# Threshold search on route weights copied to 128 partitions, 15 candidates a round; orders remade

### What is the reference?

```python
x = x + _L0_conv_ref(_ln_c(x), L0_conv_W)          # a scale per image and channel
t = _to_tokens(x)
t = t + _L0_ffn_ref(_ln_t(t), ...)                 # 8 experts, the best 2 for each token
x = _from_tokens(t, x)
x = x + _L1_conv_ref(_ln_c(x), ...)                # binarized 5-tap convolutions
t = _to_tokens(x)
t = t + _L1_ffn_ref(_ln_t(t), ...)
x = _from_tokens(t, x)

def _L1_ffn_ref(x, attention_mask, wr, br, w1, b1, w2, b2):
    b, s, d = x.shape                               # s = 56 * 56 = 3136 tokens
    weights = (jnp.einsum('bsd,do->bso', x, wr) + br)[..., 0]
    k = max(1, int(CAPACITY * s))
    kk = k - 1 if k > 1 else 1                      # 1567
    _, idx = jax.lax.top_k(weights, k)
    sel_idx = idx[:, :kk]
    sel = jnp.take_along_axis(x, sel_idx[:, :, None], axis=1)
    h = jax.nn.gelu(jnp.einsum('bkd,dh->bkh', sel, w1) + b1)
    y = jnp.einsum('bkh,hd->bkd', h, w2) + b2
    y = y * jnp.take_along_axis(weights, sel_idx, axis=1)[..., None]
    return jnp.zeros_like(x).at[batch_idx, sel_idx].set(y) + x
```

### What does the change do?

- The route weights of a chunk are computed as one row on 32 partitions (32 equal columns of weights, 16 for each image), so that 128 partitions hold four segments of the tokens, two images and 16 candidates (15, as number 0 is not counted). One instruction compares a partition's 896 weights with its candidate and counts them. A matmul sums the four segments and gives every partition all counts of its image; there are eight rounds of four bits on the bit pattern of the float, and the separate step for the sign goes.
- Four of the 28 inverse roots are taken as exp(-0.5 ln v) on ScalarE with a Newton step on VectorE, the others stay on GpSimd. Sums and roots have a place each in place of a ring of four.
- The copies of expert weights are made in quarters (2 experts) where there were halves, each quarter with a semaphore of its own.
- The first transpositions get two more banks. The 51 matmuls on zeros go; eight stand at the start.
- The whole table of times, and with it every order, is a new one. A factor 1/3136 that drops out is no longer multiplied in.

```diff
+SEGS, SLOTS = 4, 2
+assert SEGS * SLOTS >= CHUNKS
+TRIES = P // SEGS // IMG
+DIGIT_BITS = 4
+assert 1 << DIGIT_BITS == TRIES
...
-SQ_RING, VS_RING, NT_RING, G_RING, TMP_RING = 2, 4, 3, 4, 3
+SQ_RING, NT_RING, G_RING, TMP_RING = 2, 3, 4, 3
 CW_RING = BCW_RING = 2
 POOL_ADDS = (0, 2, 4)
+IDLE_FIRST = 8
...
+    tried, of = p % TRIES, p // TRIES % IMG
+    column = np.arange(IMG * TRIES)
+    late["tried"] = np.maximum(tried, 1)
+    late["pick"] = (of[:, None] == column // TRIES) * (tried[:, None] == column % TRIES) * (tried[:, None] > 0) * 1.0
+    late["other"] = np.concatenate([(of[None, :] != np.arange(IMG)[:, None]) * -FAR, np.full((1, P), -FAR)])
+    late["image"] = np.concatenate([column[None, :] // TRIES == np.arange(IMG)[:, None], column[None, :] % TRIES == 0]) * 1.0
...
-FIRST_BITS, DIGIT_BITS = 4, 3
-DIGITS = [(31 - FIRST_BITS, FIRST_BITS)] + [(b, DIGIT_BITS) for b in range(31 - FIRST_BITS - DIGIT_BITS, -1, -DIGIT_BITS)]
-assert sum(n for _, n in DIGITS) == 31
+DIGITS = list(range(32 - DIGIT_BITS, -1, -DIGIT_BITS))
+NEVER = -3.4028234e38
+FAR = 1e6
...
-    "idle": {
...
-    },
...
-EARLY_T, EARLY_N, OUT_BANKS = ("T", "Z0", "Z1", "O0"), ("N", "O1"), ("T", "N", "Z0", "Z1")
-N_USERS = ("circ_z", "circ_vec", "glog", "cw_rows", "rlog", "sign_count", "digit_count", "mask_count", "ties")
-BANKS = ("T", "N", "Z0", "Z1", "O0", "O1")
+EARLY_T, EARLY_N, OUT_BANKS = ("T", "Z0", "Z1", "O0", "Z0b", "Z1b"), ("N", "O1"), ("T", "N", "Z0", "Z1")
+N_USERS = ("circ_z", "circ_vec", "glog", "cw_rows", "rlog", "digit_count", "border", "mask_count", "ties")
+BANKS = ("T", "N", "Z0", "Z1", "O0", "O1", "Z0b", "Z1b")
...
-                    k, h = piece
-                    n = place("cw_read", k)
+                    k, q = piece
+                    n, two = place("cw_read", k), slice(2 * q, 2 * q + 2)
                     sp.wait_ge(s_rowout[n % 2], 16 * (n // 2 + 1))
                     if n >= BCW_RING:
-                        done(sp, "down", *before(BCW_RING, "cw_read", k), 4 * h + 3)
+                        done(sp, "down", *before(BCW_RING, "cw_read", k), 2 * q + 1)
                     for i in range(2):
-                        rows = rows_out[k].rearrange("(e i) t -> i e t", i=2)[i, 4 * h:4 * h + 4, :]
-                        sp.dma_start(BCW[HALF[i], n % BCW_RING, 4 * h:4 * h + 4, :],
-                                     rows.unsqueeze(0).to_broadcast([C, 4, T])).then_inc(s_cast[n % 2][h], 16)
+                        rows = rows_out[k].rearrange("(e i) t -> i e t", i=2)[i, two, :]
+                        sp.dma_start(BCW[HALF[i], n % BCW_RING, two, :],
+                                     rows.unsqueeze(0).to_broadcast([C, 2, T])).then_inc(s_cast[n % 2][q], 16)
...
+                elif name == "guess":
+
+                    layer, k = piece
+                    act.wait_ge(s_vs, place("vsum", layer, k) + 1)
+                    act.activation(LN[:, k, :], VS[:, layer - 1, k, :], ACT.Ln).then_inc(s_log, 1)
+                    act.wait_ge(s_log, place("guess", layer, k) + 1)
+                    act.activation(RS[:, layer - 1, k, :], LN[:, k, :], ACT.Exp, scale=-0.5).then_inc(s_guess, 1)
...
+                elif name == "rlog_read":
+                    k, = piece
+                    rows = slice(32 * (k // SLOTS), 32 * (k // SLOTS) + 32)
+                    full(act, "rlog", k)
+                    act.activation(WR[rows, k % SLOTS, :], B["N"][rows, 0:T], ACT.Identity,
+                                   bias=col["br"][rows, 0:1]).then_inc(s_free["N"], 1)
...
+            for _ in range(IDLE_FIRST):
+                pe.matmul(B["O1"][:, 0:T], IDLE[:, 0:P], IDLE[:, :], start=True, stop=True)
...
-                    for j in range(TILES):
-                        last = pe.matmul(B["N"][0:TL, 2 * j:2 * j + 2], tile(XH4, k, j), col["route"], start=True, stop=True)
-                    last.then_inc(s_full["N"], 1)
-                elif name in ("sign_count", "mask_count"):
-
-                    turn(*stage)
-                    pe.wait_ge(s_cnt, 2 if name == "sign_count" else 4 + len(DIGITS))
-                    pe.matmul(B["N"][0:TL, 0:2], col["ones"][0:TL, :], CN[:, 0, :], start=True, stop=True).then_inc(s_full["N"], 1)
+                    q = k // SLOTS
+                    pe.matmul(B["N"][32 * q:32 * q + 32, 0:T], col["route"], chunk(XH4, k), start=True, stop=True).then_inc(s_full["N"], 1)
+                elif name == "columns":
+
+                    h, = piece
+                    done(pe, "rlog", LAST_ROUTED)
+                    turn(*stage)
+                    for b in range(TILES):
+                        last = pe.transpose(B["T"][0:TL, b * P:(b + 1) * P], WR[:, h, b * TL:(b + 1) * TL], ident)
+                    last.then_inc(s_full["T"], 1)
                 elif name == "digit_count":
 
                     d, = piece
-                    tries = (1 << DIGITS[d][1]) - 1
-                    turn(*stage)
-                    pe.wait_ge(s_short, 1)
-                    pe.matmul(B["N"][0:TL, 0:2 * tries], col["ones"][0:1, :], SHORT[:, 0:tries, :].rearrange("p c i -> p (c i)"),
-                              start=True, stop=False)
-                    pe.wait_ge(s_cnt, 2 + d + 1)
-                    pe.matmul(B["N"][0:TL, 0:2 * tries], col["ones"][0:TL, :], CN[:, 0:tries, :].rearrange("p c i -> p (c i)"),
-                              start=False, stop=True).then_inc(s_full["N"], 1)
+                    turn(*stage)
+                    near = B["N"][:, 0:IMG * TRIES]
+                    pe.matmul(near, col["other"][0:IMG + 1, :], col["image"][0:IMG + 1, :], start=True, stop=False)
+                    pe.wait_ge(s_cnt, d + 1)
+                    pe.matmul(near, CNT[:, 0:1].to_broadcast([P, P]), col["pick"], start=False, stop=True).then_inc(s_full["N"], 1)
+                elif name == "border":
+
+                    turn(*stage)
+                    pe.wait_ge(s_thr, 1)
+                    pe.transpose(B["N"][0:TL, 0:P], BASE[:, 0:1].bitcast(F32).to_broadcast([P, TL]), ident).then_inc(s_full["N"], 1)
...
+            def as_float(to, key):
+
+                link(dve.tensor_scalar(BASE[:, 2:3], key, 31, 0x7FFFFFFF, ALU.arith_shift_right, ALU.bitwise_and))
+                link(dve.tensor_tensor(BASE[:, 2:3], BASE[:, 2:3], key, ALU.bitwise_xor))
+                link(dve.tensor_scalar(to, BASE[:, 2:3], -1, None, ALU.bitwise_xor))
...
+                elif name == "newton":
+
+                    layer, k = piece
+                    y, v = RS[:, layer - 1, k, :], VS[:, layer - 1, k, :]
+                    dve.wait_ge(s_guess, place("guess", layer, k) + 1)
+                    link(dve.scalar_tensor_tensor(NW[:, :], y, -0.5, y, ALU.mult, ALU.mult))
+                    link(dve.tensor_tensor(NW[:, :], NW[:, :], v, ALU.mult))
+                    link(dve.scalar_tensor_tensor(y, NW[:, :], 1.5, y, ALU.add, ALU.mult))
...
-                elif name == "rlog_read":
-                    k, = piece
-                    full(dve, "rlog", k)
-                    wt = WT[:, :, k * TILES:(k + 1) * TILES]
-                    bank_read(dve.tensor_tensor(wt, B["N"][0:TL, 0:2 * TILES].rearrange("p (j i) -> p i j", i=2),
-                                                BR[:, 0:1].unsqueeze(1).to_broadcast([TL, 2, TILES]), ALU.add), "rlog", k)
-                elif name == "route_sign":
-
-                    hits(WT, 0.0, ALU.is_ge)
-                elif name == "route_rank":
-
-                    full(dve, "sign_count")
-                    bank_read(dve.tensor_scalar(small(1), B["N"][0:TL, 0:2], float(TOP), None, ALU.is_ge), "sign_count")
-                    link(dve.tensor_scalar(small(2), small(1), 2.0, -1.0, ALU.mult, ALU.add))
-                    link(dve.tensor_scalar(small(3), small(1), -float(2 * TOP - PIX - 1), -float(PIX + 1 - TOP), ALU.mult, ALU.add))
-                    dve.tensor_copy(SHORT[:, :, :], TK[0:1, 3, :].unsqueeze(1).to_broadcast([1, DIGIT_MAX, 2])).then_inc(s_short, 1)
+                elif name == "steps":
+
+
+                    dve.wait_ge(s_late, 16)
+                    link(dve.tensor_copy(TRY[:, :], col["tried"]))
+                    for d, low in enumerate(DIGITS):
+                        link(dve.tensor_scalar(OFF[:, d:d + 1], TRY[:, :], low, None, ALU.logical_shift_left))
+                    as_float(OFF[:, 0:1], OFF[:, 0:1])
+                elif name == "columns_read":
+
+                    h, = piece
+                    n = min(SEGS, (CHUNKS - h + 1) // SLOTS)
+                    full(dve, "columns", h)
+                    src = B["T"][0:TL, :].rearrange("p (b q i t) -> p i q b t", b=TILES, q=SEGS, i=2)
+                    to = WT[:, :, :].rearrange("p i (k b) -> p i k b", b=TILES)
                     for i in range(2):
-                        dve.tensor_scalar(WV[:, i, :], WT[:, i, :], TK[:, 2, i:i + 1], None, ALU.mult)
-                    link(dve.memset(TF[:, 0, DIGIT_MAX, :], 0.0))
```

(121 more changed lines are left out.)

137 lines of the change are left out of this document (70 added, 67 removed), and 145 rows, old and new, of the table TIMETABLE.

### Where does the old version spend its time?

The page is one execution under the profiler, slowest core; times in us unless marked ns, Lnnn a source line. Parts: engine busy times, 40 slices in busy tenths (PEclk is TensorE's granted clock), DMA queues, the critical chain, the costliest instruction groups (busy, mean ns, idle before and its releaser), DMA issues.

```text
span 272.3 us, 4009 instructions; the slowest of 8 cores (265.1 to 272.3 us)
## 1 busy us (share of the span) xinstructions
PE 243.3 (89%) x1365; PEld 118.2 (43%) x1365; DVE 143.5 (53%) x331; ACT 126.9 (47%) x176; POOL 126.2 (46%) x100
## 2 busy tenths in 40 slices
PE   3866799789998869999999999999999998968883
PEld 3843466344453224223234434343645654434452
DVE  1684553169444982533447665567334222766755
ACT  2551046535554926556553666526572664400041
POOL 5880322254727364665658636786742543000013
PEclk9987558968999988999999999999999999965555
DMA  6900000930099306844355600000000000000006
GB/s 159 289 9 4 0 0 4 206 68 0 16 239 222 74 5 167 207 117 116 86 135 135 137 2 0 2 1 2 0 0 2 0 2 0 2 0 0 0 2 235
DMA packets 10450, 18.00 MB, mean 66 GB/s; under 512 B 848, under 2 KB 10176, under 8 KB 10432
## 3 DMA queue, kind: packets, MB, share of 16 engines
q1 hardware_dynamic: 10288, 17.63, 26.6%
q10 hardware_dynamic: 144, 0.13, 0.1%
HBM read 15.95 MB, written 1.81 MB: 65 GB/s over the span
## 4 chain that ended last, share of the span: by engine, by line
PE 63%; DVE 13%; issue 9%; POOL 7%; DMA 5%; ACT 1%; SPq 0%; DVEq 0%; POOLq 0%
PE up L824 19%; PE bank_O L833 16%; PE bank_T L772 8%; POOL rstd L642 6%; PE bank_O L850 4%; PE bank_O L892 4%; PE bank_N L781 3%; DMA weight_bcast<-cw_scratch 3%; PE bank_N L876 2%; PE bank_N L805 2%; DVE select_hits L1096 2%; DVE select_count L1098 2%; DVE weighted L1061 1%; DMA const_early<-early 1%; PE bank_N L860 1%
## 5 line engine op out<-in xcount | busy, mean ns | idle before, releaser
L651 POOL TENSOR_TENSOR x<-x,weighted 128x448 f32<-128x448 f32 x56 | 63.7, 1138 | 46.4 <-DVE weighted L1061 45.1
L728 ACT ACTIVATE gelu<-up,w_first 128x896 f32<-128x896 f32 x56 | 56.2, 1005 | 44.1 <-PE up L824 26.0
L642 POOL TENSOR_TENSOR rstd<-var_sum,minus_half 112x8 f32<-112x8 f32 x28 | 46.7, 1674 | 41.2 <-DVE var_sum L959 41.1
L824 PE MATMUL up<-norm,w_first 64*128 64x448 f32 x224 | 59.4, 610 | 0.7 <-ACT gelu L728 0.7
L833 PE MATMUL bank_O<-gelu,w_more 128*64 128x448 f32 x224 | 56.4, 582 | 3.0 <-DVE weighted L1061 3.0
L1061 DVE SCALAR_TENSOR_TENSOR weighted<-bank_O,w_first,weight_bcast 128x448 f32<-128x448 f32 x56 | 38.1, 682 | 36.8 <-PE bank_O L833 29.6
L959 DVE TENSOR_REDUCE var_sum<-square 112x8 f32<-112x520 f32 x28 | 19.4, 692 | 36.3 <-ACT square L683 34.2
L824 PEld LDWEIGHTS up<-norm,w_first 64*128 64x128 f32 x224 | 17.7, 191 | 28.7 <-issue 27.2
L772 PEld LDWEIGHTS bank_T<-const_early,x 128*112 128x112 f32 x168 | 22.4, 198 | 13.2 <-issue 9.2
L772 PE MATMUL bank_T<-const_early,x 128*112 128x128 f32 x168 | 26.5, 307 | 1.1 <-DVE x L1002 1.1
L683 ACT ACTIVATE square<-bank_T 112x512 f32<-112x512 f32 x23 | 13.7, 597 | 26.6 <-PE bank_T L772 26.6
(11 more groups left out here) (136 smaller groups left out, 256.9 us busy)
## 6 DMA issues: line engine op xcount, KB each, us to landing
weight_bcast<-cw_scratch SPq DMA_DIRECT2D x28, 448.0 KB, 6.7
x_in<-x SPq DMA_DIRECT2D x7, 224.0 KB, 6.3
out<-x SPq DMA_DIRECT2D x7, 224.0 KB, 2.0
w_more<-more SPq DMA_DIRECT2D x1, 611.5 KB, 9.7
w_first<-weights SPq DMA_DIRECT2D x1, 596.0 KB, 8.6
cw_scratch<-cw_rows SPq DMA_DIRECT2D x7, 28.0 KB, 6.2
const_late<-late SPq DMA_DIRECT2D x1, 132.0 KB, 7.2
const_early<-early ACTq DMA_DIRECT2D x1, 128.0 KB, 3.7
```

The costliest lines, as they stand in the source:

```text
L642: pool.tensor_tensor(RS[:, n % VS_RING, :], VS[:, n % VS_RING, :], HALF_NEG[0:TL, :], ALU.pow).then_inc(s_rs, 1)
L651: pool.tensor_tensor(chunk(X2, k), chunk(X2 if e else X1, k), TMP[:, slot(TMP_RING, "mulw", k, e), :], ALU.add).then_inc(s_acc, 1)
L728: act.activation(G[:, n % G_RING, :, :], Z[BANK[stage]][:, :, 0:T], func, bias=bias[:, e:e + 1]).then_inc(s_free[BANK[stage]], 1)
L824: last = pe.matmul(Z[BANK[stage]][:, i, 0:T], w[h, e, :], src[h, k * T:(k + 1) * T], start=True, stop=True)
```

### How long did it take before?

| | us |
|---|---|
| median of three timed runs | 275.25 (274.76 to 275.33) |
| the profiled execution, its own time | 274.69 |
| its span on the slowest core, number 5 | 272.3 |
| spans of the eight cores | 265.1 to 272.3 |

### Did it help?

The kernel now needs 4.4% less time.

The new kernel takes 263.22 us (median, 262.49 to 263.75) against 275.29 us beside it: 0.9564 of the time, 95% interval 0.9531 to 0.9597, so 12.1 us less. The profiled execution took 263.75 us, its span is 261.7 us on core 5, which was the slowest before as well. In some executions the cores of a die run slower at a lower granted clock (the kernel before once took 300.02 us); medians here are of all executions, ratios of the undisturbed ones alone.

A forecast was written before the change was run, and what follows sets the result against it. TensorE bounds the kernel from about 100 us until the routing weights are known, then a serial threshold search. 275.25 - 5.7 (search) + 0.6 (clock in search) - 4 (ahead of it) gives about 266; predicted 266.0 us, range 260.0 to 271.0.

The forecast's parts named there:

- Outside the search: Everything but the threshold search: 4 us gained ahead of it, less 0.6 us lost to the clock in its first rounds.
- The search saves 5.7 us: Serial threshold search, 27.1 us from last route weights to mask: eight rounds and added steps take 21.4, saving 5.7 us.
- the round: One of the search's eight rounds: 2.4 us, with nothing gained from fusing compare and count.
- The conversions: Key conversions added before the search's second round: 0.8 us.
- the transpose back: The threshold's transpose back, added to the search: 0.9 us.
- Nothing overlaps it, so all of the gain is on the path: In the threshold search: no other work overlaps it, so the whole 5.7 us saved shortens the kernel.
- The matmuls on zeros are worth 1.6 us: Fillers that keep the clock up: dropping them loses about 0.6 us in the first search rounds and 1 us early.
- The strongest way to slower: Without fillers, half clock through 20 to 60 us holds other queues up: costs 15 us, ends near 280; slower 0.05.
- The first weights kept VectorE waiting 8.13 us and come 3 us sooner in quarters: First broadcast of weights, ahead of the search: VectorE waits 8.13 us; in quarters the first part lands some 3 us sooner.
- Four roots leave GpSimd: Ahead of the search: four inverse roots leave GpSimd, counted within a 5 us gain, without a size of its own.
- TensorE's idle time up to 100 us takes earlier work: Between 0 and 100 us TensorE has idle time earlier work can fill; part of the 5 us gain ahead of search.

### Why the prediction came out right, with one step the wrong way round

The forecast was 266.0 us in a range of 260 to 271; the change brought 275.29 to 263.22 us. The gain was forecast as 9.2 us and is 12.1. The main cause is double. About 5 us come from the new search: with the old search put into the new kernel it took 268.55 us, 0.9744 of the kernel before, where the new one takes 0.9564. The other 7 come from everything else, above all from the stretch ahead of the search, where the largest single part is that the new orders put matmuls of one kind in a row: with that undone the new kernel took 268.24 us, 5.0 us more.

That the total was met this closely is partly luck. Outside the search the forecast had 3.4 us and 7 were measured; in that sum one term had the wrong sign (3.1 us), and the largest one, the order of kinds, was not in it at all.

- **The search saves 5.7 us.** It saves 4.6 by the two traces (28.1 and 23.4 us from the last route matmul to the threshold) and 5.0 by the exchange, in which the old search lost up to 1.6 us on three cores to a count that waited behind feed-forward. The reasons given hold: compare and count in one instruction takes 1.15 us for 15 candidates, as the two took for 7 before (0.57 and 0.56), so the gain is eight rounds for ten, without the sign step. What was mis-sized is the round, put at 2.4 us. The first took 2.8 us without its conversions, the later ones 2.36 to 2.52 at full clock and 2.59 at half clock; with 0.2 us more for reading the row that is the missing microsecond. The conversions (0.8) and the transpose back (0.9) measured 0.8 and 0.8.
- **Nothing overlaps it, so all of the gain is on the path.** Too simple. The last feed-forward matmuls stand between the counts, and there the gain can vanish: the new search alone in the old orders took 277.20 us against 275.20, and with a better layout 274.94 against 275.51, as on most cores a count waited behind 3.25 us of feed-forward at half clock. The search needed the orders that came with it.
- **The matmuls on zeros are worth 1.6 us.** They are worth nothing that can be measured, and 1.1 us at the most: the kernel before took 276.31 us without them and 276.31 with them, ratio 1.0016 (0.9990 to 1.0041). The argument, that the clock had fallen in spite of them, was right; the size put on it was still too large. The strongest way to slower, half clock from 20 to 60 us for 15 us, did not come: from 20 to 40 us the clock was 0.50 in place of 0.59, but from 40 to 60 us 0.84 before and after.
- **The first weights kept VectorE waiting 8.13 us and come 3 us sooner in quarters.** The 8.13 us were misread: that is how long the copy stood on the chain, and VectorE idled for 3.13 us of it, as its timeline shows. The copy of a quarter takes 5.9 us, 2.2 less; with halves put back the new kernel took 266.28 us, 3.1 more by the medians and 2.6 by the ratios. So the size was near, from a row that was read for something else.
- **Four roots leave GpSimd: counted among the gains.** This step failed, and in its sign. With these four roots back on GpSimd the new kernel took 260.13 us, 3.1 us less. Logarithm and exponential by turns made ScalarE load a table seven times more before 40 us, 1.28 us each, and the first scaled image came at 29.0 in place of 25.5 us. The row that would have priced it, a table load of 1.28 us, was in the trace before; I had not asked whether Ln and Exp share one. The Trainium skill says, on the page "ScalarE: Activation LUTs", section "Table sets: the hidden batching unit", that one load serves ln and then exp, as one set holds both. The trace disagrees: in this kernel, which warms Ln first, every change between them shows a load. The same page of the Trainium skill, section "What ACT_TABLE_LOAD costs", gives 1283 ns for a load, and with that the trace agrees.
- **TensorE's idle time up to 100 us takes earlier work.** In part: up to 105 us the trace has 84 up and 80 down matmuls of the experts where it had 82 and 72, although the first up came 3.7 us later. But the mechanism that mattered was not named. From 105 to 220 us TensorE was busy all the time before, with no idle time to fill, and there an up matmul fell from 0.256 to 0.230 us and a down from 0.243 to 0.226, some 6 us in all. A lone up (four matmuls) costs 0.95 us and the second of a pair 0.75, a lone down 0.90 and the second 0.75. An up works on arrays of 64 x 128, a down on 128 x 64. The Trainium skill, page "TensorEngine Tiling (Array Packing)", section "Key Properties", says that a change of tiling mode drains TensorE; the trace agrees in so far as a change costs 0.15 to 0.20 us here. No run separates the array's shape from what else differs between an up and a down.

By the experiments, each taken alone off the new kernel: search 5.0 us (of which up to 1.6 is waiting that the undoing itself brought), order of kinds 5.0 (of which 2.6 is such waiting), quarters 2.6 to 3.1, roots -3.1, matmuls on zeros 0 (taken off the old one). That does not have to add up to 12.1, as parts shift one another. What stays open is how much comes from work moved behind the last route matmul (the new order has two ups of the last feed-forward more there, which take 1.8 us), from the two added banks, which were not tried alone, and from other moves. That the pairs alone are not enough was seen too: made in the old kernel by exchanging neighbours they cost 3.5 us by the ratio (279.67 us against 275.20), with 5.2 us of new waiting for GELU, although an up matmul fell to 0.240 us and a down to 0.226.

### What carries over to other kernels?

Where TensorE is busy throughout, look at the order of its work and not only at the amount. The spacing from start to start of a stage alone and behind its like is in the timeline; the difference times the number of changes gives the price of alternating. But pairs need buffers for the engine behind, so lay them out with its waits in view. Before work goes to ScalarE, count the table loads that it brings between functions, not the activations. A serial search at the end is only as short as what stands between its counts: put the remaining work where it is ready and fits the gap. And a transfer's time on the chain is not the idle time of the engine that awaits it; the engine's own timeline has that.

### What did the runs show of the hardware?

- Ln and Exp by turns cost a table load of 1.28 us at each change, for activations of 0.20 us.
- Up matmuls on 64 x 128 and down matmuls on 128 x 64 arrays by turns cost 0.15 to 0.20 us at each change, at full clock.
- A compare with accumulation over 128 x 896 float32 in SBUF took 1.15 us (1.28 ns an element), as long as the compare (0.57) and the sum (0.56) over 392 elements each, for 2.3 times the elements.
- 29 matmuls on zeros of 448 columns in and behind the search did not hold the clock: it fell to half by the same count with them and without them.
